# Issuing the score product ahead of the turned product in each attention round

## What was changed

In `beside`, which issues one round, the score product now stands ahead of the turned product, and each score mask ahead of the mask of the turned product. Each wait moves with its product. The instructions and their operands stay as they are.

```diff
             def beside(step, e, unit):
 
                 for part in range(2):
+                    if unit:
+                        scores(*unit, e % PAIRS, part)
                     if step:
                         scores_t(*step, e, part)
-                    if unit:
-                        scores(*unit, e % PAIRS, part)
                     for a in range(2):
+                        if unit:
+                            score_masks(*unit, e % PAIRS, part, a)
                         if step:
                             future_masks(*step, e, part, a)
-                        if unit:
-                            score_masks(*unit, e % PAIRS, part, a)
```

## The computation

```python
xn = layernorm(x)                                  # x: 2 x 1024 x 512
s1 = q1 @ k1.T * scale + causal                    # and s2 likewise
a1, a2 = softmax(s1), softmax(s2)
aw = a1 - lam_full * a2
attn = aw @ v                                      # first attention
# in the feed-forward part:
probs = softmax(where(causal, q @ k.T / sqrt(32), min))
mod = 0.1 * tanh((probs @ v @ Wo.T) @ A)           # second attention
gate = silu(h @ W_in.T + mod * (h @ A) @ B)
out = x + attn_out + xn + (gate * (h @ W_up.T)) @ W_down.T
```

## Where the time went without the edit

| what | value |
|---|---|
| measured time, median of three | 2363.81 us |
| time of the profiled execution | 2362.7 us |
| its span | 2360.9 us |
| TensorE busy in the span | 2170.0 us (92%) |
| VectorE busy | 1497.4 us (63%) |
| ScalarE busy | 1048.4 us (44%) |
| mean granted TensorE clock | 0.964 |

### One profiled run, no edit

One profiled execution on the slowest core, in us unless ns is written; L12 is line 12 of the kernel. 1 busy time (PEld: TensorE's weight loads), 2 busy tenths in 40 slices (PEclk: granted clock), 3 DMA queues, 4 the chain that ended last, 5 costly groups with the idle time before them and its releaser, 6 DMA issues. The chain is left out here.

```text
span 2360.9 us, 42742 instructions
## 1 busy us (share of the span) xinstructions
PE 2170.0 (92%) x16776; PEld 1449.5 (61%) x16776; DVE 1497.4 (63%) x1933; ACT 1048.4 (44%) x1900; POOL 255.2 (11%) x217
## 2 busy tenths in 40 slices
PE   3798796999999999999999999999976999999999
PEld 3677674655555555555555555555565888888887
DVE  4877874677777777777777766666235444334443
ACT  3343341266666666666666665556611111111010
POOL 1533531000000000000000000000000111111111
PEclk9898897599999999999999999999987999999999
DMA  5344436333333333332223454350082000000001
GB/s 181 143 158 163 151 152 171 42 47 47 47 47 47 47 45 47 45 44 44 44 42 45 81 112 96 84 115 9 11 341 65 27 28 20 7 27 27 27 1 71
DMA packets 96872, 173.81 MB, mean 74 GB/s; under 512 B 31706, under 2 KB 44634, under 8 KB 95722
## 3 DMA queue, kind: packets, MB, share of 16 engines
q1 hardware_dynamic: 96708, 171.50, 29.9%
HBM read 108.47 MB, written 61.15 MB: 72 GB/s over the span
## 5 line engine op out<-in xcount | busy, mean ns | idle before, releaser
L1152 ACT ACTIVATE att_probs<-att_scores_t 128x512 f32<-128x512 f32 x1440 | 786.2, 601 | 465.6 <-PE att_scores_t L1061 345.4
L998 PE MATMUL att_scores<-att_k_stack,att_q_stack 48*128 48x512 f32 (+5 forms) x1920 | 705.2, 420 | 44.2 <-DVE att_neg_tops L1193 19.8
L1048 PE MATMUL att_scores_t<-att_q_stack,att_k_stack 50*128 50x512 f32 (+5 forms) x1920 | 719.2, 423 | 10.3 <-ACT att_probs L1152 10.2
L1190 DVE TENSOR_REDUCE att_neg_tops<-att_scores 128x2 f32<-128x1024 f32 x480 | 564.7, 1220 | 103.8 <-PE att_scores L998 59.3
L1048 PEld LDWEIGHTS att_scores_t<-att_q_stack,att_k_stack 50*128 50x128 f32 (+1 forms) x1920 | 349.2, 188 | 254.9 <-ACT att_probs L1152 173.1
L1193 DVE TENSOR_REDUCE att_neg_tops<-att_scores 128x8 f32<-128x1024 f32 x240 | 293.9, 1224 | 195.1 <-PE att_scores L1011 189.3
L998 PEld LDWEIGHTS att_scores<-att_k_stack,att_q_stack 48*128 48x128 f32 (+1 forms) x1920 | 354.3, 192 | 101.7 <-DVE att_neg_tops L1190 41.2
L1099 PE MATMUL att_out<-att_probs,att_v_stack 128*32 128x512 f32 (+3 forms) x3840 | 385.5, 497 | 0.0
L1658 PE MATMUL ps_gate_up<-ht_all,win 128*128 128x512 f32 x1536 | 365.3, 390 | 16.0 <-DVE win L1734 16.0
L1011 PE MATMUL att_scores<-att_masks 64*128 64x128 bf16 (+1 forms) x2304 | 352.9, 226 | 0.0
L1061 PE MATMUL att_scores_t<-att_masks 64*128 64x128 bf16 (+1 forms) x2304 | 347.0, 225 | 0.0
(11 more groups left out here) (131 smaller groups left out, 1756.8 us busy)
## 6 DMA issues: line engine op xcount, KB each, us to landing
q_parts<-q_parts SPq DMA_DIRECT2D x48, 512.0 KB, 2.7
att_q_stack<-q_parts SPq DMA_DIRECT2D x192, 128.0 KB
k_parts<-q_parts SPq DMA_DIRECT2D x24, 512.0 KB, 3.0
att_k_stack<-k_parts SPq DMA_DIRECT2D x192, 64.0 KB
att_q_stack<-q_parts SPq DMA_DIRECT2D x24, 512.0 KB
att_k_stack<-k_parts SPq DMA_DIRECT2D x24, 512.0 KB
h_parts<-ht SPq DMA_DIRECT2D x16, 512.0 KB, 3.3
ht_all<-h_parts SPq DMA_DIRECT2D x2, 4096.0 KB, 24.1
```

What stands on the lines that cost most here:

```text
L998: mm = nc.tensor.matmul(ps_s[:, bank_s + j, to:to + width], q, k, start=True, stop=diagonal is None)
L1048: mm = nc.tensor.matmul(ps_t[:, n % BANKS, to:to + width], k, q, start=True, stop=diagonal is None)
L1152: nc.scalar.activation(probs[:, (NS * g + s) % PROBS, map_of(g, s, e)], ps_t[:, n % BANKS], ACT.Exp, scale=layer_of(g).scale).then_inc(exp ...
L1190: nc.vector.tensor_reduce(tops[:, par, maps, to], ps_s[:, bank:bank + 2], AX.X, ALU.max, negate=True).then_inc(freed, 1)
```

## Timing with the edit

Run time went up by 0.63%.

The change makes the kernel slower: 2377.87 us (median of four runs, 2376.7 to 2379.11) against 2362.97 us (the three runs of the table and one more), a ratio of 1.0063 with a 95% interval of [1.0046, 1.0081]. The profiled execution took 2377.18 us; its span grew from 2360.9 to 2375.4 us, at a granted clock of 0.968 (before 0.964). In place of the 12 us forecast as a gain there is a loss of 15 us.

The account below looks back on a forecast made before the run. It took in-order TensorE, held by ScalarE or VectorE, to set the pace, with no engine saturated. A sixth of the 62.7 us difference gave 10 us, about 12 us with other groups: 2352 us, range 2322 to 2385 us.

Parts of the forecast that it names:

- the 12 us forecast as a gain: Whole kernel: 10 us estimated to come back in the 880 us first-layer stretch, about 12 us with the other groups.
- feeding VectorE first: First attention layer: VectorE, with the larger load, gains more from earlier maxima than ScalarE loses; about 10 us there.
- the waits for an exponential less those for a maximum: First-layer stretch: held times of 124.9 and 62.2 us differ by 62.7 us; a sixth returns as 10 us.
- No engine was saturated: First-layer stretch of 880 us: ScalarE's exponentials busy 548.0 us, VectorE's maxima 618.3 us, idle mostly waiting for TensorE.
- Most of it does cancel: Attention rounds: the next starts after both waits in either order, so most of the swap's effect cancels; no size given.
- The stretch chosen to show this: After 801 us: third round's scores wait until 802.42, fourth's turned product until 802.84; swapping the order moves neither start.
- The prediction's rival: First layer: a third of 62.2 us lands on ScalarE, returns as bank waits; about 21 us more; slower given 0.32.

## Looking back

### Why the prediction was wrong

- **The main cause.** TensorE takes its work in order, and with the score product (of which VectorE takes row maxima) first, its wait for one of two slots also holds the turned product (of which ScalarE takes the exponential). The attention works through 40 groups in nine steps of four rounds each. In one of the 36 rounds of a group, the first behind the turning of the row maxima (a transpose by TensorE, which takes a slot too), that wait falls when ScalarE has run dry. ScalarE's idle time there goes from 1.01 to 1.58 us in every other group of the first layer and to 1.85 us in those between. Three rounds later a turned product needs the bank (one of three) that this late exponential empties, so the next sums with the values come 1.68 us behind the first score product instead of 1.13 us. This costs 0.548 us in each of 30 groups of the first layer, 16.4 us; six groups of the second layer add 1.2 us by a way that stays open, and the other stretches of the two profiled executions take some 3 us less. With the old order put back in this round alone the kernel took 2362.44 us (before 2363.44 in the same comparison), with the new order in this round alone 2382.06 us, and the full change 2377.87 us. With this round's exponential cut from 512 to 128 columns the changed kernel took 2366.73 us, while the same cut in the kernel before left it at 2362.9 us.
- **The step that failed: that feeding VectorE first "should help more than delaying ScalarE, which has three banks of 0.6 us, hurts".** The three banks are a buffer only where they are full. Behind the turning of the maxima they are empty: ScalarE had been idle for 1.01 us even before the change. There a turned product delayed by 0.57 or 0.83 us makes the time between two sums longer by 0.55 us. And feeding VectorE first didn't help: its idle time before the maxima went from 173.1 to 180.6 us in 880 us.
- **The sum that failed: the waits for an exponential less those for a maximum, 124.9 - 62.2 us of late weight loads, and a sixth of it as gain.** The waits of a whole stage were taken for something that could be traded. Those put down to an exponential or a maximum change their name with the order: 187.1 us together before, 187.7 us after. What counts is which wait ends last in which step. In eight of the nine steps of a first-layer group the order moved the time between two sums by about 0.035 us at most; this sum doesn't show the ninth. No engine was saturated, the prediction said at its start; it gave figures for ScalarE and VectorE alone, while TensorE was busy for 848.5 of these 880 us by the profile, in which the ends of matmuls are modelled.
- **What held.** Most of it does cancel, as was said of the rounds that start after both waits: with 35 of 36 rounds in the new order the kernel's time can't be told from before. The stretch chosen to show this (from the sums of step 2 to those of step 3) is 2.279 us before and 2.264 us after. It was one of the steps that don't care, and it was read as standing for all nine. In it a turned product is held too, from 1.13 to 1.39 us behind the sums, but ScalarE still has work: it takes its four exponentials without a gap in both kernels (before at 802.19, after at 804.31 us).

```profile
802.13 0.39 PE L1048 MATMUL att_scores_t<-att_q_stack,att_k_stack 50*128 50x512 f32 x1
802.19 2.07 ACT L1152 ACTIVATE att_probs<-att_scores_t 128x512 f32<-128x512 f32 x4
```

```profile
804.31 2.07 ACT L1152 ACTIVATE att_probs<-att_scores_t 128x512 f32<-128x512 f32 x4
...
804.51 0.49 PE L1048 MATMUL att_scores_t<-att_q_stack,att_k_stack 50*128 50x512 f32 x1
```

- **The prediction's rival named the mechanism with a guess for a size.** That ScalarE starves and this returns as waits for a bank is what happened; 21 us were put down for it, a third of all waits for maxima. The trace after shows it in one late turned product a group, and the result is 15 us.
- The Trainium skill, page "Perfetto Trace Analysis", section "Optimization Strategy", says that the same gap coming again and again can mean too little SBUF or PSUM for the next tile. The trace agrees with that reading: the gap before the score product (0.49 us, in the groups between 0.76 us) is a wait for one of two slots and returns at the same round in 30 of the 32 groups of the first layer. But the gap alone is not the price: with this round's exponential cut to 128 columns the score product still waits 0.48 us, and the kernel took 2366.73 us instead of 2377.87.

### What to carry to other kernels

When two kinds of work share an in-order queue, look at each round for the one whose consumer is dry at that moment, and put that one first: here the order made no difference that could be measured in 35 of 36 rounds together, and cost 0.55 us a group in one. Before swapping, look in the timeline for the places where a side chain (here the turning of the maxima and the small VectorE work before it) makes one wait late, and ask there which engine has nothing left to do; totals of waits over a stage can't answer that.

### What the runs showed that was not expected

- An exponential of 128 columns takes 278 ns and one of 512 takes 601 ns, so a quarter of the columns costs 46% of the time. Saved in the round behind the turning of the maxima, these 323 ns came back as 325 ns of the stretch between two sums in the kernel after, and not at all in the kernel before (mean of groups 1 to 29).
- With that round alone in the new order the kernel took 2382.06 us, with all rounds 2377.87 us, in another comparison and with intervals that overlap. In the second layer the stretch takes 3.590 us with one round in the new order and 3.427 us with all; why the other rounds give this back there wasn't tried.
- In the second layer the shortened exponential gives nothing: the stretch takes 3.403 us with it, 3.427 us without it and 3.223 us in the kernel before. The loss of 0.2 us a group there has another path than in the first layer, and it stays open.
